# Rescaling factors in the float16 planes instead of through TensorE, and an earlier first key piece on ScalarE

**Profiler page.** The page is one execution under the profiler, slowest core; times in us unless marked ns, Lnnn a source line. Parts: engine busy times, 40 slices in busy tenths (PEclk is TensorE's granted clock), DMA queues, the critical chain, the costliest instruction groups (busy, mean ns, idle before and its releaser), DMA issues.

```text
span 1017.8 us, 17202 instructions
## 1 busy us (share of the span) xinstructions
PE 923.4 (91%) x6088; PEld 870.9 (86%) x6088; DVE 758.4 (75%) x1462; ACT 612.4 (60%) x986; POOL 333.5 (33%) x270
## 2 busy tenths in 40 slices
PE   5999999999999999999999999999999999997000
PEld 5999999999999999999999999999999999965000
DVE  6566669766887768787786787876789777775787
ACT  3465657666676667666686666766667668672000
POOL 3463543223333223333323333222333324400201
PEclk9999999999999999999999999999999999999555
DMA  9658574533545434544444433544453653590000
GB/s 287 132 127 164 117 156 81 105 83 67 109 74 97 104 59 89 111 78 85 73 106 85 109 74 67 107 89 92 76 104 69 137 114 86 116 286 6 0 0 5
DMA packets 256866, 99.85 MB, mean 98 GB/s; under 512 B 210448, under 2 KB 248208, under 8 KB 256784
## 3 DMA queue, kind: packets, MB, share of 16 engines
q1 hardware_dynamic: 256784, 98.79, 46.3%
HBM read 47.24 MB, written 0.13 MB: 47 GB/s over the span
## 4 chain that ended last, share of the span: by engine, by line
PE 85%; DVE 8%; POOL 2%; issue 2%; ACT 1%; DMA 1%; SPq 0%; DVEq 0%; POOLq 0%; ACTq 0%
PE p_kv L485 17%; PE p_kv L487 17%; PE p_kv L486 17%; PE p_s L485 5%; PE p_o L487 4%; PE p_o L485 4%; PE p_o L486 4%; PE p_s L487 4%; PE p_s L486 4%; PE p_f L529 2%; DVE tt L1351 2%; DVE sums L1355 2%; PE p_kv L632 1%; PE p_f L553 1%; DVE uu L1358 1%
## 5 line engine op out<-in xcount | busy, mean ns | idle before, releaser
L939 POOL TENSOR_TENSOR rc<-rc,rs 128x448 f32<-128x448 f32 x112 | 131.7, 1176 | 366.7 <-DVE rs L1096 366.7
L486 PE MATMUL p_kv<-wv_lo,ct_hi 128*128 128x256 f32 x784 | 221.8, 283 | 0.0
L485 PE MATMUL p_kv<-wv_hi,ct_hi 128*128 128x256 f32 x784 | 221.8, 283 | 0.0
L487 PE MATMUL p_kv<-wv_hi,ct_lo 128*128 128x256 f32 x784 | 221.8, 283 | 0.0
L944 POOL TENSOR_TENSOR kt_lo<-rc,kt_hi 128x448 fp32r<-128x448 f32 x112 | 152.9, 1365 | 152.5 <-ACT kt_hi L738 152.5
L1112 DVE SCALAR_TENSOR_TENSOR planes<-scores,planes 128x896 f16<-128x896 f32 x112 | 127.5, 1139 | 91.0 <-ACT planes L764 90.2
L485 PE MATMUL p_kv<-ct_hi,wk_hi 128*128 128x448 f32 x448 | 165.6, 370 | 5.1 <-DVE ct_lo L1065 5.1
L487 PE MATMUL p_kv<-ct_hi,wk_lo 128*128 128x448 f32 x448 | 164.9, 368 | 0.0
L486 PE MATMUL p_kv<-ct_lo,wk_hi 128*128 128x448 f32 x448 | 164.7, 368 | 0.0
L1128 DVE CUSTOM_DVE_ANT_0 scores<-p_s,mask_sb,n_run 128x896 f32<-128x896 f32 x112 | 128.7, 1149 | 45.8 <-PE p_s L487 44.4
L485 PEld LDWEIGHTS p_kv<-wv_hi,ct_hi 128*128 128x128 f32 x784 | 150.4, 192 | 0.5
(11 more groups left out here) (169 smaller groups left out, 1740.6 us busy)
## 6 DMA issues: line engine op xcount, KB each, us to landing
ctx_raw<-in_ctxT SPq DMA_DIRECT2D x49, 256.0 KB, 3.7
stage<-in_wq SPq DMA_DIRECT2D x16, 512.0 KB, 7.0
turned<-planes SPq DMA_TRANSPOSE x224, 3.0
cos_sb<-in_cosT SPq DMA_DIRECT2D x7, 448.0 KB, 3.6
sin_sb<-in_sinT SPq DMA_DIRECT2D x7, 448.0 KB, 4.7
mask_sb<-in_mask SPq DMA_DIRECT2D x14, 224.0 KB, 3.7
stage<-in_wk SPq DMA_DIRECT2D x4, 512.0 KB, 3.8
stage<-in_wv SPq DMA_DIRECT2D x4, 512.0 KB, 3.8
```

Of the source, the lines that this page charges most:

```text
L485: nc.tensor.matmul(out, w_hi, x_hi, start=start, stop=False)
L486: nc.tensor.matmul(out, w_hi, x_lo, start=False, stop=False)
L487: return nc.tensor.matmul(out, w_lo, x_hi, start=False, stop=stop)
L939: nc.gpsimd.tensor_tensor(rc[:, i % 2, 0:HB], rc[:, i % 2, 0:HB], rs[:, i % 2, 0:HB], ALU.add).then_inc(k_rotated, 1)
```

**Starting point.**

| what | value |
|---|---|
| median of 3 runs | 1020.07 us (1017.59 to 1020.23) |
| the profiled execution: its time, its span | 1019.61 us, 1017.8 us |
| busy: PE / DVE / ACT / POOL | 923.4 (91%) / 758.4 (75%) / 612.4 (60%) / 333.5 (33%) us |
| 130 to 907 us: PE / DVE / ACT / POOL busy | 776.36 / 593.84 / 526.15 / 262.12 of 777.00 us |
| granted TensorE clock there | 1.00 of 2.4 GHz |
| ScalarE `pt_lo` from `turned`, 128x896 | 112 times, mean 941 ns |
| ScalarE high plane, 128x896 | 112 times, mean 952 ns |
| VectorE low plane, 128x896 | 112 times, mean 1139 ns |

**Task.**

```python
q = rope(layernorm(x) @ wq); k = rope(ctx @ wk); v = ctx @ wv   # x 64x512, ctx 6272x512
attn = softmax(q @ k.T / sqrt(128) + mask)                      # for each of 32 heads
x = x + (attn @ v) @ wo
x = x + gelu(layernorm(x) @ ((w2 @ w1).T * sparse_mask) + b2)
x = x + ffn(layernorm(x))      # three small softmax-like mixes, 50 Sinkhorn steps or a linear form of them
```

**Change tried.** The planes, the scores and the turned planes get an eighth tile of 128 columns behind the seven of keys. ScalarE writes the factor of each query, repeated 128 times, into that tile of the scores, so the two planes carry it, and the transposing DMA leaves it spread over all partitions. GpSimd adds the two parts into `spread` (`spread_factor`), from which VectorE scales `acc`, now just ahead of adding to it. The two transposes on TensorE are gone. A transposing DMA now waits until the factor of the head before was read from `turned`. In the odd slot ScalarE does `keys(0)` before the second tile's exponentials instead of after them. To make room, the small buffers of the last layers move onto memory that is free by then, and three of their loads come later. The diff, with the moves of buffers and most lines of context cut:

```diff
@@ -26,6 +26,8 @@
+BF = BK + P
 NB = KEYS // BK
@@ -113,9 +115,9 @@
         R_V = region(4 * 2 * KT * 2 * DH)
-        R_S = region(4 * 2 * BK)
-        R_PLANES = region(2 * 2 * 2 * BK)
-        R_TURNED = region(2 * 2 * KT * QC)
+        R_S = region(4 * 2 * BF)
+        R_PLANES = region(2 * 2 * 2 * BF)
+        R_TURNED = region(2 * 2 * (KT + 1) * QC)
         R_PT = region(4 * 2 * KT * QC)
@@ -134,9 +136,9 @@
         v_lo = place("v_lo", [P, KT, 2 * DH], F32R, R_V + 4 * KT * 2 * DH)
-        scores = place("scores", [P, 2, BK], F32, R_S)
-        planes = place("planes", [P, 2, 2, BK], F16, R_PLANES)
-        turned = place("turned", [P, 2, 2, KT, P], F16, R_TURNED)
+        scores = place("scores", [P, 2, BF], F32, R_S)
+        planes = place("planes", [P, 2, 2, BF], F16, R_PLANES)
+        turned = place("turned", [P, 2, 2, KT + 1, P], F16, R_TURNED)
         pt_hi = place("pt_hi", [P, KT, QC], F32R, R_PT)
@@ -375,6 +387,7 @@
                     need(sp, read, 2 * (h - 1) + i + 1)
+                    need(sp, factor_spread, 2 * (h - 1) + i + 1)
                     sp.dma_start_transpose(turned[:, i, plane, :, :], planes[:, i, plane, :]).then_inc(done[i], 16)
@@ -473,7 +484,12 @@
             sp.wait_ge(pt_lo_ready, 2 * HKV * NB)
+            sp.wait_ge(factor_spread, 2 * HKV * NB)
+            for half in range(2):
+                sp.dma_start(x_again[half * TOK:(half + 1) * TOK, :], A["x"]).then_inc(x_loaded, 16)
             sp.dma_start(b2_sb[:, :], A["b2"]).then_inc(b2_loaded, 16)
+            sp.dma_start(wb_sb[:, :], A["wbranch"]).then_inc(tail_loaded, 16)
+            sp.dma_start(wf_sb[:, :, :], A["wffn"].rearrange("(c p) n -> p c n", p=P)).then_inc(tail_loaded, 16)
             sp.wait_ge(pool_step, POOL_END)
@@ -546,13 +562,6 @@
-        def pe_spread(pe, h, s, g, src):
-            for i in range(2):
-                col = 2 * (2 * g + s) + i
-                last = nc.tensor.transpose(p_f[:, i * P:(i + 1) * P], src[:, col:col + 1].to_broadcast([P, P]), ident[:, :])
-            last.then_inc(factor_spread, 1)
@@ -584,16 +593,9 @@
-            if prev:
-                pe.wait_ge(factor_ready, 2 * h)
-                need(pe, acc_scaled, h - 1)
-                if b == 0:
-                    pe.wait_ge(q_products, min(h + 2, HKV))
-                pe_spread(pe, h - 1, psn, pg, fac)
             pe_scores(pe, b, g, s, 0)
...
             if b == 0 and h + 2 < HKV:
-                need(pe, acc_scaled, h)
                 pe_project_q(pe, h + 2)
@@ -683,9 +685,6 @@
             v_count = 16 * NB - 4
-            pe.wait_ge(factor_ready, 2 * h + 2)
-            pe.wait_ge(acc_scaled, h)
-            pe_spread(pe, h, 1, UNITS - 1, fac)
             pe_inverse(pe, 2)
@@ -745,20 +744,22 @@
                 act.wait_ge(landed[i], 16 * (h + 1))
-                nc.scalar.activation(dst[:, :, q], turned[:, i, plane, :, :], ACT.Copy, scale=1.0 / LIFT).then_inc(ready, 1)
+                nc.scalar.activation(dst[:, :, q], turned[:, i, plane, 0:KT, :], ACT.Copy, scale=1.0 / LIFT).then_inc(ready, 1)
...
             act.wait_ge(scores_masked, n + 1)
-            nc.scalar.activation(fac[:, c], n_run[:, (b + 1) % 2, c], ACT.Exp, bias=n_run[:, b % 2, c], scale=-1.0
-                                 ).then_inc(factor_ready, 1)
-            nc.scalar.activation(scores[:, i, :], scores[:, i, :], ACT.Exp, bias=n_run[:, b % 2, c], scale=-1.0,
+            need(act, sums_kept, n - 1)
+            nc.scalar.activation(scores[:, i, BK:BF], n_run[:, (b + 1) % 2, c].to_broadcast([P, P]), ACT.Exp,
+                                 bias=n_run[:, b % 2, c], scale=-1.0).then_inc(factor_ready, 1)
+            nc.scalar.activation(scores[:, i, 0:BK], scores[:, i, 0:BK], ACT.Exp, bias=n_run[:, b % 2, c], scale=-1.0,
                                  accum_out=rsum[:, c]).then_inc(probs_ready, 1)
...
             h = 2 * (UNITS * b + g) + s
+            act.wait_ge(factor_ready, 2 * h + i + 1)
             act.wait_ge(probs_ready, 2 * h + i + 1)
@@ -834,6 +835,8 @@
                 act_plane(act, b, g, s, 0)
+                if s == 1:
+                    keys(0)
                 if s == 0:
@@ -852,7 +855,6 @@
                 else:
-                    keys(0)
                     keys(1)
@@ -945,6 +947,14 @@
+            def spread_factor(h, i):
+                pool.wait_ge(hi_turned[i], 16 * (h + 1))
+                pool.wait_ge(lo_turned[i], 16 * (h + 1))
+                need(pool, acc_scaled, h)
+                nc.gpsimd.tensor_tensor(spread[:, i * P:(i + 1) * P], turned[:, i, 0, KT, :], turned[:, i, 1, KT, :], ALU.add
+                                        ).then_inc(factor_spread, 1)
@@ -969,24 +979,32 @@
                     w_lo(2 * g + 2)
+                h = 2 * (UNITS * b + g)
                 if (b, g) != (0, 0):
                     rotate(b, g, 3)
+                    for i in range(2):
+                        spread_factor(h - 1, i)
                 if b == NB - 1 and g >= 2:
...
                     w_lo(2 * g + 3)
+                if nb < NB:
+                    for i in range(2):
+                        rotate(nb, ng, i)
+                    if first:
+                        rotate_q(2 * g + 3)
+                for i in range(2):
+                    spread_factor(h, i)
                 if nb == NB:
                     return
-                for i in range(2):
-                    rotate(nb, ng, i)
-                if first:
-                    rotate_q(2 * g + 3)
                 rotate(nb, ng, 2)
...
                     pool_unit(b, g)
+            for i in range(2):
+                spread_factor(8 * NB - 1, i)
             for at in (DVE_VAR2, DVE_VAR3, DVE_MS):
@@ -1125,7 +1143,7 @@
                 need(dve, planes_ready, 2 * (h - 1) + i + 1)
-                nc.vector.tensor_tensor_reduce(out=scores[:, i, :].rearrange("p (f n) -> p f n", f=2),
+                nc.vector.tensor_tensor_reduce(out=scores[:, i, 0:BK].rearrange("p (f n) -> p f n", f=2),
                                                in0=p_s[:, :, 0:HB], in1=mask_sb[:, :].rearrange("p (f n) -> p f n", f=2),
@@ -1137,13 +1155,14 @@
                     c = slice(2 * (2 * g + s) + i, 2 * (2 * g + s) + i + 1)
-                    nc.vector.scalar_tensor_tensor(out=l_run[:, c], in0=l_run[:, c], scalar=fac[:, c], in1=rsum[:, c],
+                    nc.vector.scalar_tensor_tensor(out=l_run[:, c], in0=l_run[:, c], scalar=scores[:, i, BK:BK + 1], in1=rsum[:, c],
                                                    op0=ALU.mult, op1=ALU.add).then_inc(sums_kept, 1)
...
             def acc_scale(h, head):
-                dve.wait_ge(factor_spread, h + 1)
+                dve.wait_ge(factor_spread, 2 * h + 2)
                 need(dve, acc_added, h)
-                nc.vector.tensor_tensor(acc[:, head, :], acc[:, head, :], p_f[:, 0:QC], ALU.mult).then_inc(acc_scaled, 1)
+                nc.vector.scalar_tensor_tensor(out=acc[:, head, :], in0=spread[:, :], scalar=1.0 / LIFT, in1=acc[:, head, :],
+                                               op0=ALU.mult, op1=ALU.mult).then_inc(acc_scaled, 1)
@@ -1214,8 +1233,6 @@
-                if prev:
-                    acc_scale(h - 1, ph)
                 mask_scores(b, g, s, 0)
@@ -1242,12 +1259,14 @@
                     if prev:
+                        acc_scale(h - 1, ph)
                         acc_add(h - 1, ph)
...
                     fill(2)
+                    acc_scale(h - 1, ph)
                     acc_add(h - 1, ph)
@@ -1266,11 +1285,11 @@
             h = 8 * NB - 1
-            acc_scale(h, HKV - 1)
             acc_normalise(2)
...
             wo_low(4)
+            acc_scale(h, HKV - 1)
             acc_add(h, HKV - 1)
```

More of the change, by code:

```diff
@@ L190, in perceiver @@
         ident = sb("ident", [P, P])
-        x_sb = sb("x_sb", [P, D])
         xnT = sb("xnT", [P, DC, TOK])
@@ L197, in perceiver @@
         n_run = sb("n_run", [P, 2, 16])
-        fac = sb("fac", [P, 16])
+        spread = sb("spread", [P, QC])
         rsum = sb("rsum", [P, 16])
@@ L201, in perceiver, with late @@
         l_inv = sb("l_inv", [P, 16])
-        wf_sb = sb("wf_sb", [P, DC, 24])
+        wf_sb = place("wf_sb", [P, DC, 24], F32, R_TURNED + 6656)
         hb_sb = sb("hb_sb", [TOK, 24])
         gate_sb = sb("gate_sb", [TOK, 1])
[L206 to L227, removed]
+        wb_sb = place("wb_sb", [P, P], F32, R_TURNED + 6144)
+        late_at = [R_PT]
+        def late(name, shape, dt=F32):
+            here = late_at[0]
+            late_at[0] += -(-4 * shape[1] // 32) * 32
+            return place(name, shape, dt, here)
+        lg = late("lg", [TOK, 24])
+        zz = late("zz", [TOK, 16])
+        tt = late("tt", [TOK, 16])
+        ee = late("ee", [TOK, 16])
+        uu = late("uu", [TOK, 4])
+        vv = late("vv", [TOK, 4])
+        mx6 = late("mx6", [TOK, 6])
+        mx4 = late("mx4", [TOK, 4])
+        sm4 = late("sm4", [TOK, 4])
+        lns = late("lns", [TOK, 4])
+        sh = late("sh", [TOK, 24])
```

(28 more changed lines are left out.)

**Predicted.** TensorE, busy without a gap from 130 to 907 us, was taken as the bound; about 15 us given back by removed transposes against 28 us of new waits gave 1033 us, range 1004 to 1052.

**Outcome.** New time over old: 1.0851, so slower.

The changed kernel takes 1106.2 us (median of 5 runs, 1103.96 to 1109.15) against 1020.0 us before: 1.0851 times as long, 95% interval 1.0839 to 1.0864. It is 86 us slower, 3.1 us for each of the 28 pairs of heads.

A forecast was written before the change was run, and what follows sets the result against it.

The forecast's parts named there:

- the late DMA: Odd head's transposing DMA waits for GpSimd's read of the even head's factor, behind the second key piece; last lands 512.4.
- Taking the two transposes out gives back about 15 us: TensorE, start of each of 56 slots: removing the transposes that spread the rescaling factors saves 0.22 to 0.32 us each.
- a few microseconds for ScalarE's part: Last pair of each block, where ScalarE also splits the context: may add a few microseconds.
- A wait of some 1 us per pair, 28 us in all: TensorE, each pair of heads: planes arrive at 513.4 to 514, wanted at 512.5; some 1 us, 28 times.
- TensorE's side of the sum: When TensorE wants the odd head's turned planes: at 512.8 us, less the removed transposes 512.5.
- the chain: From VectorE's products (502.0 us) through GpSimd, ScalarE, factor read (505.7) and four DMAs to ScalarE's last copy, 513.4 to 514.
- the early key copy pulls the work forward and only the saving is left, 1005 us: Rival: GpSimd's work comes earlier, DMAs overlap better, factors arrive in time; 1005 us; chance 0.30 faster by over 0.3%.

**Why the prediction was wrong.**

The forecast was 1033 us, slower, with the range 1004 to 1052; the measured time is 1106.2. The direction and the late DMA held; a second mechanism, TensorE's clock, was left out, and the size was off by a factor of more than six: 86 us instead of 13.

The main cause of the measured outcome: the transposing DMAs of every odd head wait until GpSimd has read the even head's factor, and GpSimd's stream has that read behind the next unit's first two key pieces. TensorE then stands still ahead of the value product, 62.6 us in all, and its clock falls at most of these gaps. Moving the read ahead of those two pieces, and nothing else, so with the eighth tile and the longer copies kept, gave 1012.5 us instead of 1106.2. Putting such a read and its wait into the kernel before, and nothing else, gave 1140.1 us instead of 1020. Below, a pair is an odd slot and the even slot behind it; its length is the distance from VectorE's first product of one unit's keys to that of the next.

- **"Taking the two transposes out gives back about 15 us" (0.22 to 0.32 us in each of 56 slots).** The size was right. With the read moved forward, a plain pair of slots took 29.71 us instead of 30.37, which is 0.33 per slot and 18 us in all. But about 10 us of that went at the ends of the blocks, where VectorE splits the next context and TensorE then waits for `ct_lo`; 7 us were left. The forecast had named these pairs, with a few microseconds for ScalarE's part, and did not add them.
- **"A wait of some 1 us per pair, 28 us in all."** This term was mis-sized: the waits ahead of the value product measured 62.6 us over 27 pairs, 2.3 us each. The forecast's own times gave 0.9 to 1.5 us, and it went on with the lower end. TensorE's side of the sum was right: from VectorE's first product of the pair (540.19 us) it wanted the planes after 16.3 us, as forecast. The other side was too short, since each term was taken at its undisturbed value. In the best pairs, this one among them, the chain took 18.1 us against a forecast 17.3 to 17.9: there the last of four DMAs was issued 4.1 us behind the first instead of 3.7, and GpSimd's subtraction took 1.34 us instead of 1.16.
- **The chain was taken to be the same in every pair.** It was not: behind the first block it took 18.1 to 19.4 us, and over all blocks the waits ran from 1.6 to 3.5 us. At 813.85 us GpSimd's addition took 2.19 us where it takes 1.16, beside VectorE's low plane:

```profile
813.80 1.23 DVE L1130 SCALAR_TENSOR_TENSOR planes<-scores,planes 128x1024 f16<-128x1024 f32 x1
814.94 1.24 DVE L1158 SCALAR_TENSOR_TENSOR l_run<-l_run,scores,rsum 128x1 f32<-128x1 f32 x2
...
813.85 2.19 POOL L941 TENSOR_TENSOR rc<-rc,rs 128x448 f32<-128x448 f32 x1 [0.86 <-DVE rs L1114]
```

  That pair's wait was 2.94 us instead of 1.8. Elsewhere VectorE lost instead: its low plane took 2.12 us at 546.41, when GpSimd's addition had begun at 546.29, and 1.23 us at 560.65, when it began ahead of GpSimd's next instruction:

```profile
546.41 2.12 DVE L1130 SCALAR_TENSOR_TENSOR planes<-scores,planes 128x1024 f16<-128x1024 f32 x1 [0.20 <-ACT planes L765]
560.65 1.23 DVE L1130 SCALAR_TENSOR_TENSOR planes<-scores,planes 128x1024 f16<-128x1024 f32 x1 [5.05 <-ACT planes L765]
```

  By the Trainium skill, "SBUF — State Buffer", section "Who interferes with whom", a VectorE instruction with two inputs from SBUF and a GpSimd instruction that reads SBUF exclude each other for a whole instruction; these rows agree.
- **The clock was left out, and this step failed altogether.** The forecast priced a gap at its length. The record of the granted clock shows 18 stretches of 3.4 us at 1.2 GHz inside the blocks and one of 6.8, where before it was 2.4 GHz throughout the blocks; each begins at the end of a gap, between 0.7 us before and 1.5 us behind it. TensorE did 18 products of 256 columns in such a stretch and 30 in the next 3.4 us, so one costs about 1.4 us and all of them about 28 us. The pairs bear this out: three without context work and without such a stretch took 31.73 to 31.76 us, those with one and no longer chain 33.2, so it falls on the path in full there. Keeping TensorE busy in the gap, with 20 transposes whose results nothing uses, removed nearly all of the stretches and gave 10 us net: the pairs without context work became up to 1.3 us shorter, and those in which the next context is split did not. Whether the five stretches in those pairs cost anything stays open, so the clock's share is about 21 to 28 us. By the Trainium skill, "TensorE: Matmul & The Clock Gate", section "Terms", the penalty is about the throttled time times one minus the granted fraction, which as an estimate for 68 us is 34 us; the 1.4 us measured for 3.4 us of low clock is somewhat less than the 1.7 us of that rule.

By parts, in the profiled executions the changed kernel's span is 89.6 us longer (1107.4 against 1017.8). TensorE is idle 68.0 us longer, 62.6 of it ahead of the value product. It is busy 21.6 us longer (945.0 against 923.4): the removed transposes take away 15.8 (907.6 us with the read moved forward), and the same products then take 37.4 us more. Some 28 us of these lie in the stretches of low clock; the rest was not followed up.

- **The other side, "the early key copy pulls the work forward and only the saving is left, 1005 us".** The early copy did pull it forward: with the copy put back behind the second tile's exponentials the kernel took 1164.4 us. It was not enough. The outcome nearest to 1005 us, 1012.5, came only once the read itself stood ahead of the key pieces.

**What to carry to other kernels.**

When a result moves into a buffer that another engine must empty, the place of the read in that engine's program order matters more than its duration. Here reads of 0.4 us, of data that had landed 12 us before, held the first of four DMAs back by 8 us and the last by 5.5, because they stood behind two unrelated key pieces. Follow each new wait to the instruction that releases it, and ask what stands ahead of that one in its own stream. Where TensorE runs without gaps, price a new gap with the clock that it may cost as well, and take the hand-overs of a chain at the durations they have beside other engines, not at their least.

**What the hardware showed that was not expected.**

- With a gap of 1.6 to 3.5 us in every 33 us, TensorE otherwise busy, the granted clock went to 1.2 GHz at 19 of the 27 gaps, each time between 0.7 us before and 1.5 us after TensorE resumed, and was back at 2.4 GHz 3.4 us later (once 6.8). The length of the gap alone did not decide it: the clock fell behind one of 1.80 us (ended 760.6) and stayed up behind one of 2.98 us (ended 189.9). With 2.2 us of filler work in each gap from the second block on, and at most 2.3 us of idle time behind it, it fell there once.
- A transposing DMA of 128x1024 float16 instead of 128x896 took 3.3 us to landing instead of 3.0 (medians); four waiting in a row were issued within 5.36 us.
- ScalarE's factor as 128 repeated columns took 0.38 us, as one column 0.28 to 0.30.
